# State outputs of both channel halves as one VectorE instruction of 1024 columns, and state inputs too where their PSUM banks are neighbours

## The chip, the cores and the metric

The kernel runs on one core of one Trainium2 chip. The metric is the device time of one execution in microseconds (us). A profile of one execution comes with it; its times count from the span's start. DVE is VectorE, ACT ScalarE, POOL GpSimd, PE TensorE (PEld its weight loads), SP the engine that issues DMAs.

## The reference, cut to what matters

Four sequences of 1024 tokens and 256 channels pass through two layers, each a recurrent mixer and a feed-forward network, with a layer norm after each. The change lies in the second layer's mixer, a selective state-space model with 16 states:

```python
dt  = softplus(ssm_params[..., -1:] * dt_proj_w[:, 0] + dt_proj_b)
dA  = exp(dt[..., None] * A)                       # decay, per channel, time, state
dBx = dt[..., None] * B_ssm[:, :, None, :] * x_conv[..., None]
def step(h, inp):
    dA_t, dBx_t, C_t = inp
    h = dA_t * h + dBx_t
    y_t = einsum('bdn,bn->bd', h, C_t)
    return (h, y_t)
```

For each of the 16 states n the kernel needs the product of `u` = dt * x with the row B(n) (the state's input), a scan over time, and the product of the scan with the row C(n) (the state's output); the 16 outputs are summed.

## The kernel before, in words

The work is cut into 8 chunks of T = 512 tokens (two to a sequence). Channels lie on the 128 partitions, in H = 2 halves side by side, so a full tensor of a chunk is 128x1024 and a half is 128x512, all in fp32. Five stages of different chunks run at once, a software pipeline written out by hand: `step(ahead, gate, prep, scan, tail)` of each engine gives the order of its instructions, and counting semaphores tie the engines together. Steps -1 to 2 and 7 to 10 are straight code; steps 3 to 6 are a loop of two turns of two steps, in which the values that a wait compares with are computed in registers. The scan stage works on chunk 0 in step 2, on chunks 1 to 4 in the loop, and on chunks 5, 6 and 7 in steps 7, 8 and 9.

In the scan stage each state n goes round like this:

- PE spreads row B(n) over the partitions with one matmul into a PSUM bank (`spread_B`, semaphore `B_mm`), and row C(n) into another (`spread_C`, `C_mm`). There are BRING = 3 banks of 512 columns. `spread_B(n+1)` goes into the bank of the first half's input, once that half has been scanned.
- ACT makes the decay `dA` of each half, 128x512 (`dA_ready`); four such halves are held.
- DVE `state_input` multiplies `u` by B(n), half by half, into two of the banks (`dBx_ready`). The second product overwrites B(n) itself.
- DVE `state_scan` runs one scan per half (`h_ready`). On a sequence's first chunk it starts from zero and, from state 2 on, also waits for POOL to have saved an earlier end value (`carry_saved`); on the second it starts from `carry`.
- DVE `state_output` multiplies each half of `hs` by C(n) into `hC` (`hC_ready`); POOL adds `hC` to `y` (`sum_states`, `y_sum`).

A half's instruction waits only for its own half: the first output half waits for the first scan, while the second scan runs. The next state's input waits for both output halves, since it writes the bank that held C(n).

Between the three DVE steps of a state the hand-made order puts other stages' instructions in some places. In a full step nothing stands between scan and output for the 12 states other than 2, 3, 10 and 15, and nothing between input and scan for states 1, 5, 7, 8, 10, 11 and 14 of the ten that the change can widen.

An instruction can carry one wait itself. Where the code asks for more, or where the instruction adds more than 1 to its semaphore, the built program puts the others on a wait instruction of its own just ahead of it (in the loop sometimes on a register instruction). In rows of program order below, the waits are named in the order in which they are met, so the last of several stands on the instruction itself; an instruction that adds 2 to its semaphore carries none.

Of the kernel before, what the change touches and what calls it, by code (L numbers as in the profile page):

```python
# [26 lines left out]
F32 = mybir.dt.float32  # L27
F32R = mybir.dt.float32r

P = 128  # L30
D = 256
H = D // P
L = 1024
NSEQ = 4
T = 512
# [4 lines left out]
NS = 16  # L40
# [4 lines left out]
NXK = LO + NX  # L45
UNITS = NS * H
HRING = 2
CRING = 4
ARING = 4
BRING = 3  # L50
# [18 lines left out]
def build(nc, xT, x, par, ffb, rows, gateT, outT, inT, xpT, opT, w1a, w2a, w1b, w2b, out):  # L69
    ctx = ExitStack()  # L70
    with ctx:
        def sb(name, shape, dt=F32):
            return ctx.enter_context(nc.sbuf_tensor(name, shape, dt))

        def bank(name):
            return ctx.enter_context(nc.psum_tensor(name, [P, T], F32))

        def sem(name):
            return ctx.enter_context(nc.semaphore(name))
# [3 lines left out]
        sel = sb("sel", [P, NX], F32R)  # L83
# [42 lines left out]
        stack = [sb(f"stack{n}", [P, T], F32R) for n in range(2)]  # L126
# [3 lines left out]
        u = [sb(f"u{n}", [P, H, T]) for n in range(2)]  # L130

        dA = sb("dA", [P, ARING, T])
        hs = sb("hs", [P, HRING, H, T])
        hC = sb("hC", [P, CRING, H, T])
# [17 lines left out]
        pA = [bank("pA0"), bank("pA1")]  # L152
        pM = bank("pM")
        pC = [bank("pC0"), bank("pC1")]
        pBC = [bank(f"pBC{n}") for n in range(BRING)]

        def B_bank(n):
            return pBC[2 * n % BRING]

        def C_bank(n):  # L160
            return pBC[(2 * n + 1) % BRING]

        def input_banks(n):

            return pBC[(2 * n - 1) % BRING], B_bank(n)


        names = """ident_zeroed ident_ready const_ready small_loaded xp_zeroed sel_ready
# [9 lines left out]
        S = {n: sem(n) for n in names}  # L178
# [34 lines left out]
        def num(ch):  # L213
            return PER_SEQ * ch[0] + ch[1]

        def first(ch):

            return isinstance(ch[0], int) and num(ch) == 0
# [55 lines left out]
        def _(pool):  # L274
# [94 lines left out]
            def sum_states(ch, n):  # L369

                c = num(ch)
                if n == 1 and not first(ch):
                    pool.wait_ge(S["yg_ready"], c)
                pool.wait_ge(S["hC_ready"], UNITS * c + H * n + H)
                if n > 1:
                    pool.wait_ge(S["y_sum"], ADDS * c + n - 1)
                so_far = hC[:, 0, :, :] if n == 1 else y[:]
                nc.gpsimd.tensor_tensor(y[:], so_far, hC[:, n % CRING, :, :], ALU.add).then_inc(S["y_sum"], 1)  # L378
# [9 lines left out]
            def step(ahead, gate, prep, scan, tail):  # L388
                if scan is not None:
                    save_carry(scan, 0)  # L390
                    save_carry(scan, 1)
                    sum_states(scan, 1)
# [4 lines left out]
                if scan is not None:  # L397
                    save_carry(scan, 2)
                    sum_states(scan, 2)
                    save_carry(scan, 3)  # L400
                    sum_states(scan, 3)
# [397 lines left out]
        def _(dve):  # L799
            V = nc.vector  # L800
# [158 lines left out]
            def state_input(ch, n):  # L959

                c = num(ch)
                if n == 0:
                    dve.wait_ge(S["u_ready"], c + 1)
                else:
                    dve.wait_ge(S["hC_ready"], UNITS * c + H * n)
                dve.wait_ge(S["B_mm"], NS * c + n + 1)
                for h in range(H):
                    V.tensor_tensor(input_banks(n)[h][:], u[ch[1]][:, h, :], B_bank(n)[:], ALU.mult).then_inc(S["dBx_ready"], 1)  # L968

            def state_scan(ch, n):  # L970
                q, p = ch
                c = num(ch)
                if p == 0 and n >= HRING:
                    dve.wait_ge(S["carry_saved"], NS * q + n + 1 - HRING)
                elif p == 1 and n < HRING:
                    dve.wait_ge(S["carry_saved"], NS * q + NS + n + 1 - HRING)
                for h in range(H):
                    k = H * n + h
                    dve.wait_ge(S["dBx_ready"], UNITS * c + k + 1)
                    dve.wait_ge(S["dA_ready"], UNITS * c + k + 1)  # L980
                    V.tensor_tensor_scan(hs[:, n % HRING, h, :], dA[:, k % ARING, :], input_banks(n)[h][:],  # L981
                                         0.0 if p == 0 else carry[:, n, h:h + 1], ALU.mult, ALU.add).then_inc(S["h_ready"], 1)

            def state_output(ch, n):
                c = num(ch)
                dve.wait_ge(S["C_mm"], NS * c + n + 1)

                if n >= CRING:
                    dve.wait_ge(S["y_sum"], ADDS * c + max(n - CRING, 1))
                elif not first(ch):  # L990
                    dve.wait_ge(S["y_sum"], ADDS * c + n + 1 - CRING)
                for h in range(H):
                    dve.wait_ge(S["h_ready"], UNITS * c + H * n + h + 1)
                    V.tensor_tensor(hC[:, n % CRING, h, :], hs[:, n % HRING, h, :], C_bank(n)[:], ALU.mult).then_inc(S["hC_ready"], 1)  # L994

            def readout(ch, gate):
                if gate is not None:
# [22 lines left out]
            def step(ahead, gate, prep, scan, tail):  # L1020
                if scan is not None:
                    state_input(scan, 0)
                if prep is not None:
                    history(prep)
                if scan is not None:
                    state_scan(scan, 0)
                    state_output(scan, 0)
                if prep is not None:
                    add_ffn0(prep, 0, tail)
                if scan is not None:  # L1030
                    state_input(scan, 1)
                    state_scan(scan, 1)
                    state_output(scan, 1)
# [4 lines left out]
                if scan is not None:  # L1038
                    state_input(scan, 2)
                if prep is not None:  # L1040
                    row_stats(LN_PREP, prep, x2[prep[1]])
                if scan is not None:
                    state_scan(scan, 2)
                if prep is not None:
                    row_moments(LN_PREP, prep)
                if scan is not None:
                    state_output(scan, 2)
# [112 lines left out]
        def _(pe):  # L1160
# [123 lines left out]

            def spread(dst, ch, row):

                return nc.tensor.matmul(dst[:], sel[0:NXK, row:row + 1].to_broadcast([NXK, P]), stack[ch[1]][0:NXK, :],  # L1287
                                        start=True, stop=True)

            def dt_row(ch):  # L1290
                pe.wait_ge(S["stack_ready"], num(ch) + 1)
                spread(pM, ch, 2 * NS).then_inc(S["s_mm"], 1)

            def spread_B(ch, n):
                c = num(ch)
                if n == 0:
                    pe.wait_ge(S["stack_ready"], c + 1)
                if not (first(ch) and n == 0):
                    pe.wait_ge(S["h_ready"], UNITS * c + H * (n - 1) + (1 if n else H))
                spread(B_bank(n), ch, n).then_inc(S["B_mm"], 1)  # L1300

            def spread_C(ch, n):
                c = num(ch)
                if n > 0:
                    pe.wait_ge(S["h_ready"], UNITS * c + H * n)
                elif not first(ch):
                    pe.wait_ge(S["hC_ready"], UNITS * c)
                spread(C_bank(n), ch, NS + n).then_inc(S["C_mm"], 1)

            def out_proj1(ch, prep):  # L1310
# [14 lines left out]
            def step(ahead, gate, prep, scan, tail):  # L1325
                if prep is not None:
                    down(0, prep, 1, 0)
                if scan is not None:
                    spread_B(scan, 1)
                    spread_C(scan, 1)  # L1330
# [7 lines left out]
                if scan is not None:  # L1338
                    spread_C(scan, 2)
# [9 lines left out]
                if scan is not None:  # L1349
                    spread_C(scan, 3)  # L1350
# [58 lines left out]
                if prep is not None:  # L1409
                    dt_row(prep)  # L1410
# [93 lines left out]
```

## Time and profile before

| | |
|---|---|
| median of 3 runs | 1121.71 us (1120.54 to 1122.82) |
| profiled execution, first to last instruction | 1118.2 us |
| DVE busy over that span | 911.4 us (82%), 1250 instructions |
| PE busy | 831.4 us (74%) |
| POOL busy | 688.4 us (62%) |
| ACT busy | 634.9 us (57%) |

For the profiled execution the profile gives the span; the median of the timed runs is 3.5 us above it, which is taken as the part outside the first and the last instruction. An instruction's time in the profile reaches from its start to its end; two neighbours on DVE can overlap by a little, so what an instruction costs is read from its start to the next one's start.

### The profile page before, as it was taken

The numbers are of one execution on the slowest core, as the hardware profiler recorded it, in microseconds if no ns is written. First come the engines' busy times: TensorE is split into PE (matmuls) and PEld (weight loads), VectorE is DVE, ScalarE is ACT, GpSimd is POOL, SyncE is SP. The second block draws the span as 40 slices with busy tenths as digits, with TensorE's granted clock in tenths as the row PEclk, the third lists the DMA queues.
The fourth block names the chain that finished last, engine by engine and source line by source line (L and its number), as shares of the span: only waits on it lengthen the run. The fifth ranks groups of instructions, "written<-read, shape, count | busy, mean of one in ns | idle before, by whom it ended". The sixth has DMA issues, their size and how long they took to land. (4 is left out here: it accounts for less than half of the span.)

```text
span 1118.2 us, 9795 instructions
## 1 busy us (share of the span) xinstructions
PE 831.4 (74%) x2536; PEld 501.1 (45%) x2536; DVE 911.4 (82%) x1250; ACT 634.9 (57%) x1016; POOL 688.4 (62%) x460
## 2 busy tenths in 40 slices
PE   2368469647877997798869986988788888269376
PEld 1126226223634664465436543656354645035144
DVE  0303227999999999999999999999999999999911
ACT  3533564747376756686668657766746376334221
POOL 2131373669755995689567967796749575845410
PEclk9779769767988998899889989999988889559678
DMA  8000000000000010001000000001000000000000
GB/s 300 0 19 19 0 20 19 1 19 0 1 1 0 1 57 1 1 1 58 1 0 0 23 34 0 0 0 38 1 1 1 19 1 1 19 1 0 19 1 19
DMA packets 9219, 19.42 MB, mean 17 GB/s; under 512 B 1360, under 2 KB 3920, under 8 KB 9168
## 3 DMA queue, kind: packets, MB, share of 16 engines
q1 hardware_dynamic: 9168, 18.88, 5.0%
q14 instruction: 36, 0.29, 0.1%
q8 instruction: 15, 0.25, 0.1%
HBM read 14.68 MB, written 4.19 MB: 17 GB/s over the span
## 5 line engine op out<-in xcount | busy, mean ns | idle before, releaser
L378 POOL TENSOR_TENSOR y<-y,hC 128x1024 f32<-128x1024 f32 x112 | 295.3, 2637 | 56.5 <-DVE hC L994 53.5
L1287 PE MATMUL pBC<-stack,sel 97*128 97x512 f32 x256 | 156.5, 626 | 119.5 <-DVE hs L981 116.2
L660 ACT ACTIVATE dA<-dt,A_neg 128x512 f32<-128x512 f32 x256 | 174.1, 718 | 121.3 <-DVE hs L981 110.6
L1174 PE MATMUL pC<-w,hT 128*128 128x256 f32 x1024 | 233.2, 382 | 5.9 <-ACT hT L584 5.8
L1174 PEld LDWEIGHTS pC<-w,hT 128*128 128x128 f32 x1024 | 194.6, 191 | 42.2 <-ACT hT L584 10.6
L968 DVE TENSOR_TENSOR pBC<-u,pBC 128x512 f32<-128x512 f32 x256 | 164.6, 688 | 19.9 <-PE pBC L1287 17.9
L994 DVE TENSOR_TENSOR hC<-hs,pBC 128x512 f32<-128x512 f32 x256 | 161.1, 670 | 0.1
L981 DVE TENSOR_TENSOR_SCAN hs<-dA,carry,pBC 128x512 f32<-128x512 f32 x128 | 156.4, 1264 | 0.0
L981 DVE TENSOR_TENSOR_SCAN hs<-dA,pBC 128x512 f32<-128x512 f32 x128 | 148.5, 1201 | 2.0 <-POOL carry L386 1.2
L584 ACT ACTIVATE hT<-pA,ffb_sb 128x512 f32<-128x512 f32 x128 | 86.9, 686 | 97.2 <-PE pA L1167 97.0
L1287 PEld LDWEIGHTS pBC<-stack,sel 97*128 97x128 f32 x256 | 53.0, 207 | 193.9 <-DVE hs L981 165.6
L1167 PE MATMUL pA<-x1T,w 128*128 128x512 f32 x256 | 127.1, 646 | 1.7 <-ACT x1T L576 1.4
L1167 PE MATMUL pA<-tg,w 128*128 128x512 f32 x256 | 120.9, 609 | 0.7 <-ACT tg L576 0.7
L1174 PE MATMUL pC<-out_w,st 128*128 128x256 f32 x128 | 46.9, 546 | 56.8 <-DVE st L903 56.8
L293 POOL TENSOR_TENSOR ve<-mv,eps_rows 128x4 f32<-128x4 f32 x32 | 8.4, 263 | 120.0 <-DVE mv L843 120.0
L1167 PEld LDWEIGHTS pA<-x1T,w 128*128 128x128 f32 x256 | 53.4, 210 | 63.8 <-issue 60.1
L326 POOL TENSOR_TENSOR yg<-yg,v 128x1024 f32<-128x1024 f32 x24 | 59.9, 2496 | 33.4 <-ACT v L611 33.4
L316 POOL TENSOR_TENSOR conv<-conv,yg 128x1024 f32<-128x1024 f32 x24 | 56.6, 2356 | 37.2 <-ACT yg L505 37.2
L562 ACT ACTIVATE x<-x,shift,rstd 128x256 f32<-128x256 f32 x96 | 49.8, 589 | 51.4 <-POOL shift L299 51.4
L1167 PE MATMUL pA<-conv,gate_w 128*128 128x512 f32 x128 | 60.0, 616 | 21.5 <-POOL conv L316 21.5
L1167 PEld LDWEIGHTS pA<-tg,w 128*128 128x128 f32 x256 | 49.9, 196 | 53.3 <-issue 50.0
L1174 PEld LDWEIGHTS pC<-out_w,st 128*128 128x128 f32 x128 | 36.0, 289 | 70.8 <-issue 40.1
(118 smaller groups left out, 1256.8 us busy)
## 6 DMA issues: line engine op xcount, KB each, us to landing
xt<-xT SPq DMA_DIRECT2D x8, 515.0 KB, 5.1
xtok<-x SPq DMA_DIRECT2D x8, 512.0 KB, 4.5
out<-x3b SPq DMA_DIRECT2D x8, 512.0 KB, 2.9
w<-w1a SPq DMA_DIRECT2D x1, 1024.0 KB, 9.0
w<-w2a SPq DMA_DIRECT2D x1, 1024.0 KB, 11.3
w<-w1b SPq DMA_DIRECT2D x1, 1024.0 KB, 9.1
w<-w2b SPq DMA_DIRECT2D x1, 1024.0 KB, 10.9
gate_w<-gateT SPq DMA_DIRECT2D x1, 512.0 KB, 6.9
```

Source lines behind the costliest of these rows:

```text
L316: nc.gpsimd.tensor_tensor(conv[:], conv[:], tap[:], ALU.add).then_inc(S["conv_sum"], 1)
L326: nc.gpsimd.tensor_tensor(cv[:], cv[:], v[:], ALU.add).then_inc(S["mconv_sum"], 1)
L378: nc.gpsimd.tensor_tensor(y[:], so_far, hC[:, n % CRING, :, :], ALU.add).then_inc(S["y_sum"], 1)
L562: nc.scalar.activation(rows[:, b, :], rows[:, b, :], ACT.Identity, bias=shift[n][:, b:b + 1], scale=rstd[n][:, b:b + 1]).then_inc(norm_rea ...
L584: nc.scalar.activation(hT[:, f, :], pA[f % 2][:], ACT.Relu, bias=ffb_sb[:, layer, f:f + 1]).then_inc(done, 1)
L660: nc.scalar.activation(dA[:, k % ARING, :], dt[:, h, :], ACT.Exp, scale=A_neg[:, h, n:n + 1]).then_inc(S["dA_ready"], 1)
L968: V.tensor_tensor(input_banks(n)[h][:], u[ch[1]][:, h, :], B_bank(n)[:], ALU.mult).then_inc(S["dBx_ready"], 1)
L981: V.tensor_tensor_scan(hs[:, n % HRING, h, :], dA[:, k % ARING, :], input_banks(n)[h][:], 0.0 if p == 0 else carry[:, n, h:h + 1], ALU.mul ...
L994: V.tensor_tensor(hC[:, n % CRING, h, :], hs[:, n % HRING, h, :], C_bank(n)[:], ALU.mult).then_inc(S["hC_ready"], 1)
L1167: mm = nc.tensor.matmul(dst, w[:, k, lo:lo + dst.shape[0]], src(k), start=k == 0, stop=k == H - 1)
L1174: mm = nc.tensor.matmul(dst[:, b * D:b * D + D], src(k, t0), w[:, k, :], start=k == 0, stop=k == nk - 1)
L1287: return nc.tensor.matmul(dst[:], sel[0:NXK, row:row + 1].to_broadcast([NXK, P]), stack[ch[1]][0:NXK, :], start=True, stop=True)
```

## The change

`state_output` becomes one instruction over 128x1024 that reads C(n) twice by a broadcast, and waits for both scans. `state_input` becomes one instruction where the bank of its first half lies just below the bank of its second; with three banks that is so for ten states of sixteen (all but 0, 3, 6, 9, 12 and 15), and there it adds 2 to `dBx_ready` at its end. The three banks are declared as one tensor, and `hC_ready` counts states, not halves.

```diff
-        pBC = [bank(f"pBC{n}") for n in range(BRING)]
+        pBC = ctx.enter_context(nc.psum_tensor("pBC", [P, BRING, T], F32))
...
         def input_banks(n):
 
-            return pBC[(2 * n - 1) % BRING], B_bank(n)
+            return (2 * n - 1) % BRING, 2 * n % BRING
...
-                pool.wait_ge(S["hC_ready"], UNITS * c + H * n + H)
+                pool.wait_ge(S["hC_ready"], NS * c + n + 1)
...
                 else:
-                    dve.wait_ge(S["hC_ready"], UNITS * c + H * n)
+                    dve.wait_ge(S["hC_ready"], NS * c + n)
                 dve.wait_ge(S["B_mm"], NS * c + n + 1)
-                for h in range(H):
-                    V.tensor_tensor(input_banks(n)[h][:], u[ch[1]][:, h, :], B_bank(n)[:], ALU.mult).then_inc(S["dBx_ready"], 1)
+                other, own = input_banks(n)
+                if other + 1 == own:
+                    V.tensor_tensor(pBC[:, other:own + 1, :], u[ch[1]][:], B_bank(n).unsqueeze(1).to_broadcast([P, H, T]),
+                                    ALU.mult).then_inc(S["dBx_ready"], H)
+                else:
+                    V.tensor_tensor(pBC[:, other, :], u[ch[1]][:, 0, :], B_bank(n), ALU.mult).then_inc(S["dBx_ready"], 1)
+                    V.tensor_tensor(pBC[:, own, :], u[ch[1]][:, 1, :], B_bank(n), ALU.mult).then_inc(S["dBx_ready"], 1)
...
-                for h in range(H):
-                    dve.wait_ge(S["h_ready"], UNITS * c + H * n + h + 1)
-                    V.tensor_tensor(hC[:, n % CRING, h, :], hs[:, n % HRING, h, :], C_bank(n)[:], ALU.mult).then_inc(S["hC_ready"], 1)
+                dve.wait_ge(S["h_ready"], UNITS * c + H * n + H)
+                V.tensor_tensor(hC[:, n % CRING, :, :], hs[:, n % HRING, :, :], C_bank(n).unsqueeze(1).to_broadcast([P, H, T]),
+                                ALU.mult).then_inc(S["hC_ready"], 1)
```

First place: DVE in the loop's first step, from the end of the gate stage's recurrence (L903) over state 7 to the input of state 8. Names: `pBC` are the three banks, `hs` the scans (this view names them SCALAR_TENSOR_TENSOR), `hC` the outputs. Before:

```order
L903 SCALAR_TENSOR_TENSOR st<-decay,st,tg 128x512
L966 REGISTER_ALU [waits hC_ready]
L968 TENSOR_TENSOR pBC<-u,pBC 128x512 [waits B_mm]
L968 TENSOR_TENSOR pBC<-u,pBC 128x512
L979 REGISTER_ALU
L981 SCALAR_TENSOR_TENSOR hs<-dA,carry,pBC 128x512 [waits dA_ready,dBx_ready]
L979 REGISTER_ALU
L981 SCALAR_TENSOR_TENSOR hs<-dA,carry,pBC 128x512 [waits dA_ready,dBx_ready]
L989 REGISTER_ALU [waits C_mm]
L994 TENSOR_TENSOR hC<-hs,pBC 128x512 [waits h_ready,y_sum]
L994 TENSOR_TENSOR hC<-hs,pBC 128x512 [waits h_ready]
```

The same place with the change:

```order
L903 SCALAR_TENSOR_TENSOR st<-decay,st,tg 128x512
L966 REGISTER_ALU [waits hC_ready]
L969 TENSOR_TENSOR pBC<-u,pBC 128x1024 [waits B_mm]
L984 REGISTER_ALU
L986 SCALAR_TENSOR_TENSOR hs<-dA,carry,pBC 128x512 [waits dA_ready,dBx_ready]
L984 REGISTER_ALU
L986 SCALAR_TENSOR_TENSOR hs<-dA,carry,pBC 128x512 [waits dA_ready,dBx_ready]
L994 REGISTER_ALU [waits C_mm]
L998 TENSOR_TENSOR hC<-hs,pBC 128x1024 [waits h_ready,y_sum]
```

Nothing changed its place; each pair became one row, and the first scan and the output now wait for the instruction directly ahead of them instead of for the one before that.

Second place: DVE in the straight code at the end, chunk 7, two states with nothing between their steps. Before:

```order
L994 TENSOR_TENSOR hC<-hs,pBC 128x512 [waits h_ready]
L968 TENSOR_TENSOR pBC<-u,pBC 128x512 [waits B_mm,hC_ready]
L968 TENSOR_TENSOR pBC<-u,pBC 128x512
L981 SCALAR_TENSOR_TENSOR hs<-dA,carry,pBC 128x512 [waits dA_ready,dBx_ready] x2
L994 TENSOR_TENSOR hC<-hs,pBC 128x512 [waits h_ready,y_sum,C_mm]
L994 TENSOR_TENSOR hC<-hs,pBC 128x512 [waits h_ready]
L968 TENSOR_TENSOR pBC<-u,pBC 128x512 [waits B_mm,hC_ready]
```

The same place with the change:

```order
L998 TENSOR_TENSOR hC<-hs,pBC 128x1024 [waits h_ready,y_sum,C_mm]
L969 TENSOR_TENSOR pBC<-u,pBC 128x1024 [waits B_mm,hC_ready]
L986 SCALAR_TENSOR_TENSOR hs<-dA,carry,pBC 128x512 [waits dA_ready,dBx_ready] x2
L998 TENSOR_TENSOR hC<-hs,pBC 128x1024 [waits h_ready,y_sum,C_mm]
L969 TENSOR_TENSOR pBC<-u,pBC 128x1024 [waits B_mm,hC_ready]
```

Here the wait for `hC_ready`, which stood on the first input half, moved onto the wait instruction ahead of the wide input.

## Rows read from the trace of the kernel before

**Rows 1.** The profile's page, part 1: busy us of each engine.

```profile
PE 831.4 (74%) x2536; PEld 501.1 (45%) x2536; DVE 911.4 (82%) x1250; ACT 634.9 (57%) x1016; POOL 688.4 (62%) x460
```

**Rows 2.** Busy time by stretch: length, then PE, PEld, DVE, ACT, POOL.

```profile
0.00:176.00 176.00, 95.41 (x252) 53.03 (x253) 43.58 (x67) 86.46 (x140) 61.69 (x51) 0.82 0.18 57
176.00:1060.00 884.00, 697.61 (x2165) 422.80 (x2163) 860.48 (x1162) 537.60 (x859) 620.26 (x401) 0.88 0.03 10
```

**Rows 3.** DVE's waits in 176 to 1062 us: total, times, longest.

```profile
DVE pBC L968 <- PE pBC L1287: 17.9, 11, 4.2
DVE yg L1000 <- POOL y L378: 2.5, 1, 2.5
DVE inj L936 <- POOL inj L360: 1.7, 1, 1.7
```

**Rows 4.** Groups of DVE instructions: busy us, mean ns, idle before.

```profile
L968 DVE TENSOR_TENSOR pBC<-u,pBC 128x512 f32<-128x512 f32 x256 | 164.6, 688 | 19.9 <-PE pBC L1287 17.9 <-DVE u L955 0.2
L994 DVE TENSOR_TENSOR hC<-hs,pBC 128x512 f32<-128x512 f32 x256 | 161.1, 670 | 0.1
L981 DVE TENSOR_TENSOR_SCAN hs<-dA,carry,pBC 128x512 f32<-128x512 f32 x128 | 156.4, 1264 | 0.0
```

**Rows 5.** DVE timeline, states 8 and 9 of chunk 3: start, length (equal neighbours merged).

```profile
589.91 2.44 DVE L981 TENSOR_TENSOR_SCAN hs<-dA,carry,pBC 128x512 f32<-128x512 f32 x2
592.27 1.26 DVE L994 TENSOR_TENSOR hC<-hs,pBC 128x512 f32<-128x512 f32 x2
593.45 1.22 DVE L923 SCALAR_TENSOR_TENSOR v<-v,yg 128x1024 f32<-128x1024 f32 x1
594.59 1.28 DVE L968 TENSOR_TENSOR pBC<-u,pBC 128x512 f32<-128x512 f32 x2
595.78 2.44 DVE L981 TENSOR_TENSOR_SCAN hs<-dA,carry,pBC 128x512 f32<-128x512 f32 x2
```

**Rows 6.** DVE timeline, chunk 0's gate stage.

```profile
30.22 0.69 DVE L859 TENSOR_SCALAR decay<-decay 128x1024 f32<-128x1024 f32 x1 [21.97 <-ACT decay L523]
31.02 2.46 DVE L867 TENSOR_TENSOR_SCAN st<-decay,st,clip 128x512 f32<-128x512 f32 x2
33.51 1.22 DVE L873 TENSOR_TENSOR decay<-st 128x1024 f32<-128x1024 f32 x1
34.65 0.69 DVE L878 TENSOR_SCALAR inj<-inj 128x1024 f32<-128x1024 f32 x1
35.37 0.69 DVE L883 TENSOR_SCALAR inj<-inj 128x1024 f32<-128x1024 f32 x1
...
40.66 1.23 DVE L895 SCALAR_TENSOR_TENSOR tg<-tg,inj 128x1024 f32<-128x1024 f32 x1 [3.46 <-ACT inj L545]
41.99 2.46 DVE L903 TENSOR_TENSOR_SCAN st<-decay,st,tg 128x512 f32<-128x512 f32 x2
```

**Rows 7.** DVE timeline, chunk 7, output followed by the next input.

```profile
1001.39 1.26 DVE L994 TENSOR_TENSOR hC<-hs,pBC 128x512 f32<-128x512 f32 x2
1002.68 1.29 DVE L968 TENSOR_TENSOR pBC<-u,pBC 128x512 f32<-128x512 f32 x2
1003.89 2.45 DVE L981 TENSOR_TENSOR_SCAN hs<-dA,carry,pBC 128x512 f32<-128x512 f32 x2
1006.25 1.26 DVE L994 TENSOR_TENSOR hC<-hs,pBC 128x512 f32<-128x512 f32 x2
```

**Rows 8.** The same in the loop, states 11 and 12 of chunk 3.

```profile
610.75 1.26 DVE L994 TENSOR_TENSOR hC<-hs,pBC 128x512 f32<-128x512 f32 x2
612.14 1.29 DVE L968 TENSOR_TENSOR pBC<-u,pBC 128x512 f32<-128x512 f32 x2
```

**Rows 9.** Timeline of DVE, then PE, around state 8's input in chunk 3.

```profile
576.79 5.99 DVE L903 TENSOR_TENSOR_SCAN st<-decay,st,tg 128x512 f32<-128x512 f32 x2
...
586.24 1.25 DVE L994 TENSOR_TENSOR hC<-hs,pBC 128x512 f32<-128x512 f32 x2
588.71 1.29 DVE L968 TENSOR_TENSOR pBC<-u,pBC 128x512 f32<-128x512 f32 x2 [1.22 <-PE pBC L1287]
...
582.83 5.61 PE L1174 MATMUL pC<-out_w,st 128*128 128x256 f32 x16 [5.77 <-DVE st L903]
588.09 0.58 PE L1287 MATMUL pBC<-stack,sel 97*128 97x512 f32 x1
```

**Rows 10.** Timeline after chunk 7's last output.

```profile
1057.23 1.26 DVE L994 TENSOR_TENSOR hC<-hs,pBC 128x512 f32<-128x512 f32 x2
1058.57 2.34 POOL L378 TENSOR_TENSOR y<-y,hC 128x1024 f32<-128x1024 f32 x1 [2.51 <-DVE hC L994]
1060.94 1.22 DVE L1000 SCALAR_TENSOR_TENSOR yg<-y,zz 128x1024 f32<-128x1024 f32 x1 [2.45 <-POOL y L378]
```

More of the change, by code:

```diff
@@ L154, in build @@
         pC = [bank("pC0"), bank("pC1")]
-        pBC = [bank(f"pBC{n}") for n in range(BRING)]
+        pBC = ctx.enter_context(nc.psum_tensor("pBC", [P, BRING, T], F32))
         def B_bank(n):
-            return pBC[2 * n % BRING]
+            return pBC[:, 2 * n % BRING, :]
         def C_bank(n):
-            return pBC[(2 * n + 1) % BRING]
+            return pBC[:, (2 * n + 1) % BRING, :]
         def input_banks(n):
-            return pBC[(2 * n - 1) % BRING], B_bank(n)
+            return (2 * n - 1) % BRING, 2 * n % BRING
         names = """ident_zeroed ident_ready const_ready small_loaded xp_zeroed sel_ready
@@ L980, in state_scan @@
                     dve.wait_ge(S["dA_ready"], UNITS * c + k + 1)
-                    V.tensor_tensor_scan(hs[:, n % HRING, h, :], dA[:, k % ARING, :], input_banks(n)[h][:],
+                    V.tensor_tensor_scan(hs[:, n % HRING, h, :], dA[:, k % ARING, :], pBC[:, input_banks(n)[h], :],
                                          0.0 if p == 0 else carry[:, n, h:h + 1], ALU.mult, ALU.add).then_inc(S["h_ready"], 1)
@@ L1285, in spread @@
             def spread(dst, ch, row):
-                return nc.tensor.matmul(dst[:], sel[0:NXK, row:row + 1].to_broadcast([NXK, P]), stack[ch[1]][0:NXK, :],
+                return nc.tensor.matmul(dst, sel[0:NXK, row:row + 1].to_broadcast([NXK, P]), stack[ch[1]][0:NXK, :],
                                         start=True, stop=True)
@@ L1291, in dt_row @@
                 pe.wait_ge(S["stack_ready"], num(ch) + 1)
-                spread(pM, ch, 2 * NS).then_inc(S["s_mm"], 1)
+                spread(pM[:], ch, 2 * NS).then_inc(S["s_mm"], 1)
             def spread_B(ch, n):
@@ L1306, in spread_C @@
                 elif not first(ch):
-                    pe.wait_ge(S["hC_ready"], UNITS * c)
+                    pe.wait_ge(S["hC_ready"], NS * c)
                 spread(C_bank(n), ch, NS + n).then_inc(S["C_mm"], 1)
```

## The prediction

> **What bounds the kernel now.** I read the page's busy line first, then the busy time by stretch. Over the whole span DVE is the busiest engine, but only at 82% [rows 1]. The stretches say where the rest is: before 176 us DVE is busy for 43.6 of 176 us, while the pipeline fills; from 176 to 1060 us, which is the whole scan stage of all eight chunks, it is busy for 860.5 of 884 us, and PE for 697.6 [rows 2]. DVE is the bound there. Its waits in that stretch are few, and the largest group is state inputs that wait for PE's spread of B, 17.9 us in 11 waits [rows 3]. After the last state output all is serial: POOL adds the last state in 2.34 us, and DVE starts the readout right after it [rows 10]. So a nanosecond more on DVE between 176 and 1057 us is one more at the end, except where it falls into one of those waits. The changed instructions all lie in that stretch: 256 input halves of 688 ns and 256 output halves of 670 ns [rows 4].
>
> **How DVE instructions follow each other.** Everything here turns on three distances, which the timeline gives.
> - *No wait, or one met earlier.* L873 starts at 33.51 and lasts 1.22, L878 starts at 34.65: 0.08 us before the end of the one ahead [rows 6]. The same between scans and outputs (589.91 + 2.44 = 592.35 against 592.27), and between inputs and scans (594.59 + 1.28 = 595.87 against 595.78) [rows 5]. So in the kernel before, an output that follows its scans directly starts 0.08 early, because its first half waits for a scan that ended over 1 us ago; a scan starts 0.09 before the second input half ends.
> - *Wait on the instruction itself for the one directly ahead.* L878 starts at 34.65 and lasts 0.69, L883, which reads its result, starts at 35.37: 0.03 after the end. L873 behind the scans of L867: 31.02 + 2.46 = 33.48 against 33.51, 0.03 too [rows 6]. An input directly behind its output: 1001.39 + 1.26 = 1002.65 against 1002.68, 0.03 [rows 7].
> - *The same wait on a wait instruction ahead.* L867 waits so for L859: 30.22 + 0.69 = 30.91 against 31.02, 0.11. L903 for L895: 41.89 against 41.99, 0.10 [rows 6]. In the loop, where a register instruction stands between as well, 610.75 + 1.26 = 612.01 against 612.14, 0.13 [rows 8].
>
> So a wait for the instruction directly ahead costs 0.03 + 0.08 or 0.09 = 0.12 us if it is on the instruction (rounding up by what two decimals hide), and 0.10 + 0.08 or 0.09 = 0.19 us on a wait instruction, against none.
>
> **The change, part by part.**
> - *128 output pairs become one.* A pair takes 592.27 to 593.45 = 1.18 us from start to start; an instruction of 1024 columns, all in SBUF, takes 593.45 to 594.59 = 1.14 [rows 5]. The trace has no wide one with a PSUM operand. The bounds: 1.14 from that row, and 1.18, no gain at all. I take 1.135, since L873's pitch is the same 1.14 and the halves with PSUM operands show no more than 0.60 each, like any others. 0.045 x 128 = -5.8 us.
> - *80 input pairs (10 states x 8 chunks) become one.* 594.59 to 595.78 = 1.19 [rows 5], against the same 1.135: 0.055 x 80 = -4.4 us. The 208 saved issues are thus worth 10.2 us.
> - *Outputs that follow the scans directly.* In the program order these are 12 states a chunk in chunks 0 to 5, 14 in chunk 6 and 16 in chunk 7: 102. The wait for `h_ready` has now to see the scan directly ahead, and in all of them it stands on the wait instruction. 102 x 0.19 = +19.4 us. In the other 26 an instruction of another stage lies between (four BN_AGGR, L867, L951) and covers it: nothing.
> - *Scans that follow a wide input directly.* Seven a chunk in chunks 0 to 5, 8 in chunk 6 and 9 in chunk 7: 59. In 44 the wait for `dBx_ready` is on the scan: 44 x 0.12 = +5.3. In 15 (straight code where the scan also waits for a saved carry) it is on the wait instruction: 15 x 0.19 = +2.9. The other 21 are covered by BN_STATS, L878 or L936.
> - *Wide inputs that follow their output directly.* That wait is there already, 0.03 [rows 7]. An instruction that adds 2 carries no wait, so in the 14 such places of the straight code it moves to the wait instruction, 0.10: 14 x 0.07 = +1.0. In the loop the only such place is state 8, which waits for PE anyway.
> - *The other engines.* PE's `spread_B(n+1)` still goes on the first scan, ACT's decays on each scan, and POOL's sum needed both halves before; none gets more to do but some register instructions. Nothing. Queued behind DVE's later output are the next input and POOL's sum; POOL is idle for 264 of 884 us [rows 2] and takes it.
>
> Sum: -10.2 + 19.4 + 5.3 + 2.9 + 1.0 = +18.4 us.
>
> **What the waits give back.** State 8's input waits for B(8), which PE issues behind the output projection, which waits for L903: 586.24 + 1.25 = 587.49 to 588.71 in chunk 3 [rows 9]. Between L903 and that wait lie the input, scans and output of state 7, which get longer by (0.12 - 0.055) + (0.19 - 0.045) = 0.21 us while PE's work does not move. Of the 11 waits for B in all, 6 are of this kind; I give 0.2 us to each of the 11, and to the one of L936 for POOL [rows 3]: -2.4 us. Net +16.0.
>
> The profiled span 1118.2 becomes 1134.2; the median stands 3.5 us above the span, so 1121.7 + 16.0 = 1137.7, 1.4% slower.
>
> **A rule that speaks against this.** The rows say that two dependent neighbours on DVE cost 0.11 to 0.21 us more than independent ones [rows 6, 8]. The Trainium skill says otherwise (VectorE: DVE Perf Modes, Rules for kernel authors, and The DRAIN you can't avoid): minimize the number of operations, not semaphores, since eight chained copies took as long with a semaphore after each as with one at the end. By that rule only the saving would be left, the first rival below. The same skill puts the overhead of a DVE instruction at about 60 ns on SBUF and about 125 ns on PSUM (Perfetto Trace Analysis, Optimizing Scalar/DVE Operations); by an estimate from that page the 208 issues would be worth 12 to 26 us. The trace does not bear that out: beside a half's 0.59 us from start to start, the other 512 columns of a wide one add 1.14 - 0.59 = 0.55, so an issue is worth some 0.04 to 0.05 [rows 5].
>
> **The rivals.**
> - *Faster: the waits cost nothing, as each half's own wait does now.* DVE would start the wide output early, behind the scan, as it does now, and -10.2 us would be left: 1111.5. Against it stand all the pairs of rows 6, where a dependent instruction never starts before the end of the one ahead; it decides from the point where the wait costs less than 0.06 us a place (10.2 over the 175 places). 5%.
> - *The wait instruction adds nothing over the wait itself behind long work*, since the sequencer has decoded the rest meanwhile: 161 places x 0.12 = 19.3, less 10.2 and about 2 given back: +7, 1129. For it: only two straight-code pairs show 0.10 to 0.11. 15%.
> - *Dearer.* In the loop the distance is 0.13 as at 612.14 [rows 8], for outputs and scans alike, and the wide form gains nothing over a pair (bounds above): 48 outputs x 0.03 and 28 scans x 0.10 add 4.2, the lost saving up to 10: up to 1152, as a middle 1145. 12%.
> - *The delay is swallowed*: PE's waits for the first scan are so long already (PE is busy 698 of 884 us) that they take none of it; but if ACT, POOL or PE were the true bound at many places, DVE would show more waits than the 24 us of 884 that rows 2 leave. Within 0.2% (2.2 us, about what a measurement of this kernel can tell): 3%.
> - My forecast, 1137.7, its own range 1133 to 1142: 65%.
>
> **How the numbers follow.** The low end, 1129, is the case of the cheap wait instruction, the high end, 1145, the middle of the dear case; outside lie the faster rival, the swallowed delay and the dear case's upper half, together under 2 in 10. Faster: 0.05; within 0.2%: 0.03; slower: 0.92.
>
> **What the profile of the changed kernel would show.** DVE with 208 fewer instructions (1250 to 1042). The wide output at 1.20 to 1.24 us each, the wide input the same, with 1.13 to 1.15 from start to start where the next does not wait. In the timeline a wide output behind scans starting 0.10 after their end, and a scan behind a wide input 0.03 after it in the loop. A plain round of one state in chunk 7 (input, scans, output), 1001.39 to 1006.25 = 4.86 us before [rows 7], at about 5.1. The waits for B at state 8 shorter by 0.2 us. I am wrong if the wide output starts before the scan's end, or if the wide form takes less than 1.1 us from start to start, which would mean that a PSUM operand carries a price of its own that the halves pay twice.

## The result and the profile after

The changed kernel takes 1141.61 us (median of 4, 1140.78 to 1141.78) against 1121.55 for the kernel before in the same session (median of 4): a ratio of 1.0181, 95% interval 1.0166 to 1.0195, or 20 us slower. The forecast was 1137.7 us, range 1129 to 1145, with 0.92 on slower. The profiled execution spans 1140.0 us against 1118.2. Every run whose span is listed is 1.8 us longer than that span, so the part outside the first and the last instruction is 1.8 us and not 3.5; the forecast added the same part before and after, and does not hang on it.

The changed kernel's page, part 1, which answers to [rows 1]:

```profile
PE 837.0 (73%) x2536; PEld 501.0 (44%) x2536; DVE 916.0 (80%) x1042; ACT 635.9 (56%) x1016; POOL 688.4 (60%) x460
```

DVE has its 208 instructions less, and is busy for 4.6 us more. Busy time by stretch, which answers to [rows 2]:

```profile
0.00:176.00 176.00, 94.81 (x246) 52.09 (x247) 43.59 (x67) 85.13 (x138) 60.37 (x51) 0.82 0.17 57
176.00:1080.00 904.00, 703.69 (x2171) 423.57 (x2170) 864.84 (x954) 539.91 (x861) 620.14 (x400) 0.88 0.03 10
```

The first 176 us are the same to 0.01 us of DVE time. The scan stage now ends near 1080 where it ended near 1060, and DVE is idle for 39 us of it where it was for 24. So 4.4 us of the loss are busy time and 15.6 are distance between instructions. From the first state input to the end of the last output it is 881.8 us before and 902.2 after. What follows that output is 59.7 us in both. Ahead of the stage the changed kernel's profiled run is 1.3 us later, in code that the change leaves alone; with that the spans differ by 21.8 us where the medians differ by 20.1. The groups, which answer to [rows 4]:

```profile
L998 DVE TENSOR_TENSOR hC<-hs,pBC 128x1024 f32<-128x1024 f32 x128 | 155.6, 1216 | 12.3
L969 DVE TENSOR_TENSOR pBC<-u,pBC 128x1024 f32<-128x1024 f32 x80 | 97.7, 1221 | 16.7 <-PE pBC L1292 15.5 <-DVE hC L998 0.2
L972 DVE TENSOR_TENSOR pBC<-u,pBC 128x512 f32<-128x512 f32 x48 | 33.1, 689 | 5.7 <-PE pBC L1292 4.2 <-DVE u L955 0.2
```

The outputs, which had 0.1 us of idle time ahead of them, have 12.3, with no releaser named: that is the scan right ahead on the same engine. The wide forms last 1216 and 1221 ns, no more than the wide ones in SBUF did (1.22 in [rows 5]). The timeline shows the distances, first in the loop, then in the straight code of chunk 0, then in that of chunk 7 (start, length):

```profile
617.87 1.22 DVE L969 TENSOR_TENSOR pBC<-u,pBC 128x1024 f32<-128x1024 f32 x1
619.13 2.45 DVE L986 TENSOR_TENSOR_SCAN hs<-dA,carry,pBC 128x512 f32<-128x512 f32 x2
621.68 1.22 DVE L998 TENSOR_TENSOR hC<-hs,pBC 128x1024 f32<-128x1024 f32 x1
623.03 0.70 DVE L972 TENSOR_TENSOR pBC<-u,pBC 128x512 f32<-128x512 f32 x1
...
214.46 1.22 DVE L969 TENSOR_TENSOR pBC<-u,pBC 128x1024 f32<-128x1024 f32 x1
215.77 2.33 DVE L986 TENSOR_TENSOR_SCAN hs<-dA,pBC 128x512 f32<-128x512 f32 x2
218.23 1.22 DVE L998 TENSOR_TENSOR hC<-hs,pBC 128x1024 f32<-128x1024 f32 x1
219.37 1.22 DVE L888 SCALAR_TENSOR_TENSOR tg<-tg,conv 128x1024 f32<-128x1024 f32 x1
...
1015.46 1.22 DVE L998 TENSOR_TENSOR hC<-hs,pBC 128x1024 f32<-128x1024 f32 x1
1016.77 1.23 DVE L969 TENSOR_TENSOR pBC<-u,pBC 128x1024 f32<-128x1024 f32 x1
1018.04 2.45 DVE L986 TENSOR_TENSOR_SCAN hs<-dA,carry,pBC 128x512 f32<-128x512 f32 x2
1020.62 1.22 DVE L998 TENSOR_TENSOR hC<-hs,pBC 128x1024 f32<-128x1024 f32 x1
```

A scan behind a wide input starts at 619.13, 0.04 after its end at 619.09, where the wait is on the scan; at 215.77, 0.09 after, where it is on a wait instruction. A wide output starts 0.10 after its scans in the loop (621.68 against 619.13 + 2.45 = 621.58), where the wait instruction holds one wait, and 0.13 after in the straight code (218.23 against 218.10), where it holds two. Over the whole trace these are 46 outputs with one wait there, at 0.103 to 0.105, and 56 with two, at 0.132 to 0.134. The wide input behind its output, whose wait moved to the wait instruction, starts 0.09 after it (1016.77 against 1016.68). A round in chunk 7, from output to output, takes 5.16 (1015.46 to 1020.62), where it took 4.86 and some 5.1 were forecast. Where nothing is waited for, the wide output costs 1.14 from start to start (218.23 to 219.37).

Summed over every DVE instruction from 175 us on, from its start, its end and the next one's start (an end-to-start distance counts as negative where they overlap), the two traces differ as follows. The third column is the forecast's term.

| | before to after, us | forecast |
|---|---|---|
| distance scan to output, 102 places | -8.1 to +12.2 = **+20.4** | +19.4 |
| distance input to scan, 95 places, 59 of them changed | -8.4 to -0.4 = **+7.9** | +8.2 |
| distance output to input | +0.7 | +1.0 |
| outputs themselves (length, less overlap inside a pair) | -5.4 | -5.8 |
| inputs themselves | -5.1 | -4.4 |
| L923 (v), 7 instructions | +9.65 | none |
| L895, L936, L941, L951, L955, L878 | -8.1 | none |
| waits of over 0.2 us | +0.7 | -2.4 |
| all that is left | -0.3 | |
| sum | +20.5 | +16.0 |

So the forecast had two things wrong: it had nothing for L923, which became twice as long, and for the others, which became shorter, and it had the waits wrong. L923 belongs to the stage that prepares the next chunk and only runs between the instructions of the scans; below, its chunk is that of the scans around it. Its group before, then after:

```profile
L923 DVE SCALAR_TENSOR_TENSOR v<-v,yg 128x1024 f32<-128x1024 f32 x8 | 11.2, 1400 | 8.5 <-ACT v L620 8.5
```
```profile
L923 DVE SCALAR_TENSOR_TENSOR v<-v,yg 128x1024 f32<-128x1024 f32 x8 | 20.8, 2606 | 8.5 <-ACT v L620 8.5
```

POOL's timeline at L923 of chunk 3 shows what it meets. Before (L923 from 593.45 to 594.67, [rows 5]):

```profile
593.59 3.30 POOL L339 TENSOR_TENSOR x<-x,rows_sb 128x1024 f32<-128x1024 f32 x1 [2.90 <-ACT x L556]
```

After, POOL and then DVE:

```profile
601.33 2.36 POOL L339 TENSOR_TENSOR x<-x,rows_sb 128x1024 f32<-128x1024 f32 x1 [2.91 <-ACT x L556]
```
```profile
596.51 1.23 DVE L969 TENSOR_TENSOR pBC<-u,pBC 128x1024 f32<-128x1024 f32 x1 [1.50 <-PE pBC L1292]
...
601.47 3.30 DVE L923 SCALAR_TENSOR_TENSOR v<-v,yg 128x1024 f32<-128x1024 f32 x1
```

Before, L923 was first by 0.14 us and lasted 1.22 while POOL's instruction took 3.30. After, POOL's was first by 0.14 us; it took 2.36 (to 603.69), and L923 lasted until 604.77, 1.08 us after POOL's end. Over all the long cases of L923, L895, L936 and L941 in these traces the length is 1.08 us plus the overlap with a POOL instruction that started earlier. Whoever starts second waits. L923 changed sides in chunks 1 to 5, all five in which it had been just ahead of L339, by 0.27 to 0.29 us in four of them and by 1.0 in chunk 2. The Trainium skill has this as a rule (SBUF — State Buffer, Who interferes with whom): a VectorE instruction with two SBUF inputs and a GpSimd one that reads SBUF exclude each other, and the order of issue decides who stands. The traces agree: the one that came second took 3.30 us, L923 in place of 1.22 or POOL's in place of 2.36.

The traces also show why so little was enough. Both instructions follow state 8's input at a distance of their own. POOL's L339, which waits for ACT, starts 4.81 to 4.89 us after that input in chunks 1 to 5 before. L923 stands behind the input, scans and output of state 8, and starts 4.62 or 4.74 us after it (588.71 to 593.45 in chunk 3), so it led by 0.07 to 0.27. With the change that round is 0.22 to 0.25 us longer (596.51 to 601.47 is 4.96), while POOL starts 4.79 to 4.82 after the input, but for chunk 2, where it is 4.08: there DVE itself came late to the input, whose wait for B(8) was 0.19 us in place of 1.98.

A later v also delays the x projection on PE and with it B(10): the waits of L969 for PE now come in 14 places, and those behind BN_STATS at state 10 are new, one each in chunks 1 to 5 (0.3 to 1.9 us).

### The profile page after: what moved, and what is told of

Its sections match the earlier page's. It is cut to its first block and busy times, and to the rows that moved or that the text cites. A ratio compares the mean times of both kernels' runs of the same rounds, so it can differ in the third digit from the quotient of the medians.

```text
span 1140.0 us, 9659 instructions
## 1 busy us (share of the span) xinstructions
PE 837.0 (73%) x2536; PEld 501.0 (44%) x2536; DVE 916.0 (80%) x1042; ACT 635.9 (56%) x1016; POOL 688.4 (60%) x460
## 5 line engine op out<-in xcount | busy, mean ns | idle before, releaser
L1292 PE MATMUL pBC<-stack,sel 97*128 97x512 f32 x256 | 153.0, 614 | 121.5 <-DVE hs L986 119.2
L998 DVE TENSOR_TENSOR hC<-hs,pBC 128x1024 f32<-128x1024 f32 x128 | 155.6, 1216 | 12.3
L986 DVE TENSOR_TENSOR_SCAN hs<-dA,pBC 128x512 f32<-128x512 f32 x128 | 148.7, 1203 | 3.1 <-ACT dA L660 1.5
L969 DVE TENSOR_TENSOR pBC<-u,pBC 128x1024 f32<-128x1024 f32 x80 | 97.7, 1221 | 16.7 <-PE pBC L1292 15.5
```

The source lines that it names most:

```text
L969: V.tensor_tensor(pBC[:, other:own + 1, :], u[ch[1]][:], B_bank(n).unsqueeze(1).to_broadcast([P, H, T]), ALU.mult).then_inc(S["dBx_ready"], H)
L998: V.tensor_tensor(hC[:, n % CRING, :, :], hs[:, n % HRING, :, :], C_bank(n).unsqueeze(1).to_broadcast([P, H, T]), ALU.mult).then_inc(S["hC ...
L1292: return nc.tensor.matmul(dst, sel[0:NXK, row:row + 1].to_broadcast([NXK, P]), stack[ch[1]][0:NXK, :], start=True, stop=True)
```

## The experiments

Each run is set against runs of the kernel before on the same chip; the medians of that kernel were 1120.5 us (the first four), 1121.0 (the next four) and 1120.1 (the last three). The change itself was timed in a session of its own, so where a run is compared with it, each is taken by its difference from its own kernel before (+20.1 us for the change). Terms are read from the trace of one run each.

**The waits without the width.** The kernel before, with the first output half waiting for both scans:

```diff
-                    dve.wait_ge(S["h_ready"], UNITS * c + H * n + h + 1)
+                    dve.wait_ge(S["h_ready"], UNITS * c + H * n + H)
```

> The kernel before, with one thing changed: the first output half waits for both scans, as the wide output does; both halves stay 512 columns wide. Theory A (the loss is the price of waiting for the scan directly ahead): 102 outputs start 0.10 to 0.13 us after their scan's end instead of 0.08 before it, 102 x 0.20 = +20 us, about 1141. Rival B (the loss comes from the wide instructions themselves, their two PSUM banks or the broadcast): nothing is wide here, so 1121 to 1123.

Measured: 1141.91 us, ratio 1.0164 (1.0113 to 1.0215); three of the four runs at 1141.6 to 1142.6, one at 1131.4. The distance scan to output went up by 20.4 us in the sum, as in the change. Its timeline in chunk 7:

```profile
1023.21 2.45 DVE L981 TENSOR_TENSOR_SCAN hs<-dA,carry,pBC 128x512 f32<-128x512 f32 x2
1025.79 1.28 DVE L994 TENSOR_TENSOR hC<-hs,pBC 128x512 f32<-128x512 f32 x2
```

1025.79 against 1025.66, 0.13 after the end. A loss as large as the change's is there with no wide instruction at all: rival B is out. That the two are equal is chance: this run has neither the input's waits (+7.9 us) nor the saved issues (-10.5), and its output halves cost 2.6 us more than before. L923 was long here as well (2348 ns on the mean), which the expectation did not hold: the round of state 8 is 0.21 to 0.25 us longer, and L923 changed sides in four of the five chunks.

**The same for the inputs.** The kernel before, with the first scan of the ten states waiting for both input halves:

```diff
-                    dve.wait_ge(S["dBx_ready"], UNITS * c + k + 1)
-                    dve.wait_ge(S["dA_ready"], UNITS * c + k + 1)
+                    both = n % BRING and h == 0
+                    if both and not isinstance(q, int):
+                        dve.wait_ge(S["dA_ready"], UNITS * c + k + 1)
+                        dve.wait_ge(S["dBx_ready"], UNITS * c + k + 2)
+                    else:
+                        dve.wait_ge(S["dBx_ready"], UNITS * c + k + (2 if both else 1))
+                        dve.wait_ge(S["dA_ready"], UNITS * c + k + 1)
```

> The kernel before, with one thing changed: in the ten states whose input the change widens, the first scan waits for both input halves; the halves stay 512 wide. Theory A: 59 scans that follow their input directly start 0.03 (on the instruction, 44) or 0.09 to 0.10 (15) after its end instead of 0.09 before, +7.9 us, about 1129. Rival B: 1121 to 1123.

Measured: 1125.25 us, ratio 1.0044 (1.0028 to 1.0061), 5 us where 8 were expected. The distance input to scan went up by 7.9 us in the sum, exactly the term; 3.4 us of waits over 0.2 us went away, and collisions with POOL about cancelled.

**Outputs wide alone**, with the inputs left in halves (`if False:` in the place of `if other + 1 == own:`).

> The change with outputs wide and all inputs in halves. Theory A: the 102 waits at 0.20 less 128 saved issues at 0.043, +20.4 - 5.4 = +15 us against the kernel before, about 1136.5. If width itself were slow, it would stand above the kernel whose first output half only waits for both scans; by theory A it stands 5.4 us below it.

Measured: 1126.7 us, ratio 1.0058 (1.0041 to 1.0075). That is 6 us slower and not 15. The terms are there (scan to output +20.2, outputs -5.5), but the round of state 8 is only 0.15 to 0.18 us longer, so L923 changed sides in one chunk only (mean 1640 ns); the other colliding instructions became 7.5 us shorter, and the waits 3.3 us. The direct terms were right, the total was missed by the collisions.

**Ten inputs wide alone**, with the outputs in halves as before.

> The change with ten states' inputs wide and all outputs in halves. Theory A: +7.9 for the waits, -5.1 for 80 saved issues, +0.7 for the wait that moves to a wait instruction: +3.5 us, about 1125, and 5 us below the kernel in which the first scan only waits for both input halves. With the outputs-wide run it should add up to the whole change, unless the collisions with GpSimd differ: 15 + 3.5 = 18.5 of 20.

Measured: 1120.01 us, ratio 0.9999 (0.9989 to 1.0008): no change, where 3.5 us were expected. Terms: input to scan +7.9, inputs -5.2, output to input +0.4; waits -1.5 and collisions -1.6 make up for them. The round of state 8 is only 0.07 us longer, and L923 did not change sides in any chunk. The two halves of the change do not add up: 6 and 0 us against 20.

**Wide only where it is covered.** An instruction of another stage stands between in all the places that stay wide (26 outputs, 21 inputs; a wide output adds 2 to `hC_ready`, which counts halves again):

```diff
-                if other + 1 == own:
+                if covered:
...
+                if covered:
+                    dve.wait_ge(S["h_ready"], UNITS * c + H * n + H)
+                    V.tensor_tensor(hC[:, n % CRING, :, :], hs[:, n % HRING, :, :], C_bank(n).unsqueeze(1).to_broadcast([P, H, T]),
+                                    ALU.mult).then_inc(S["hC_ready"], H)
+                    return
```

> Wide only where another stage's instruction stands between: outputs of states 2, 3, 10 and 15, inputs of states 2, 4 and 13, in the steps where that stage is there (26 outputs, 21 inputs). Theory A: no wait is laid open, so only the saved issues are left, 26 x 0.043 + 21 x 0.064 = 2.5 us faster than the kernel before, about 1119. Rival B (the wide form costs): slower than before. A shift of collisions with GpSimd can add or take 2 us.

Measured: 1123.32 us median of 12, ratio 1.0008 (0.9996 to 1.0021). The runs fall into two groups, five at 1118.7 to 1119.3 and seven at 1123.1 to 1124.1; the profiled one has a span of 1116.8, 1.4 below the kernel before. Of this 1.4, 1.1 lie ahead of the scan stage, in code that the edit leaves alone. The saved issues are there in its trace (outputs -1.8, inputs -1.5, scan to output +0.1), but the collisions with POOL cost 1.7 us more and the waits 0.9, so that the stage gained only 0.3 us. Of the second group there is no profile. Its runs list a mean granted TensorE clock of 0.856 to 0.857, the first group's 0.863; whether that is a cause or follows from another one stays open.

**Where the wait stands.** The change, with the wait for both scans on the output itself:

```diff
+                apart(dve)
                 dve.wait_ge(S["h_ready"], UNITS * c + H * n + H)
```

`apart` adds one to a semaphore that nobody reads, as a separate instruction that takes the waits named before it.

> The change, with the wait for both scans on the wide output itself: a semaphore instruction ahead of it takes the waits for C and for the sums. Theory A with a price for where the wait stands: 102 starts move from 0.12 on the mean to 0.03 after the scan's end, 102 x 0.09 = 9 us faster than the change, about 1132.5. Rival (the distance is the time that a finished scan needs to be seen, wherever the wait stands): 1141.

Measured: 1131.88 us, ratio 1.0096 (1.0082 to 1.0111), +10.9 us against the change's +20.1, so 9 us faster than the change. Chunk 7:

```profile
1010.94 2.45 DVE L986 TENSOR_TENSOR_SCAN hs<-dA,carry,pBC 128x512 f32<-128x512 f32 x2
1013.43 1.22 DVE L999 TENSOR_TENSOR hC<-hs,pBC 128x1024 f32<-128x1024 f32 x1
```

1013.43 against 1013.39, 0.04 after the end. The sum of these distances fell by 8.6 us; L923's 3.4 us less and the other collisions' 3.4 more cancel. So of the 0.20 us of an output's wait 0.08 is the place of the wait and 0.12 the dependence.

**L923 moved.** The change, with the v activation ahead of state 8's output:

```diff
                     state_scan(scan, 8)
-                    state_output(scan, 8)
                 if prep is not None:
                     mconv_silu(prep)
                 if scan is not None:
+                    state_output(scan, 8)
```

> The change, with one instruction moved: the v activation of the next stage (L923) stands between scan and output of state 8 instead of behind the output. In the change it takes 2.6 us on the mean where it took 1.4, since GpSimd's weighting of x starts just ahead of it. Theory C (the rest of the result is this collision and what follows from it, the later x projection and B(10)): L923 back at 1.2 to 1.4 us, no wait for B(10), output 8 covered: 8 to 11 us faster than the change, about 1132. Rival: the collision moves to another instruction and nothing is gained beyond the covered output, 1 us.

Measured: 1124.46 us, ratio 1.0033 (1.002 to 1.0046), 17 us faster than the change: more than expected. L923 is at 1203 ns in all chunks (-11.2 us against the change), and the waits over 0.2 us fell by 7.3 us, B(10)'s among them.

**Both edits together.**

> The two edits before this together: the wait on the wide output itself and L923 ahead of output 8. If they are independent, 9 + 9 = 18 us faster than the change, about 1123.5, still not faster than the kernel before.

Measured: 1120.65 us, ratio 0.9995 (0.9986 to 1.0004): level with the kernel before, 3 us better than expected. All 208 issues are saved here and some 19 us of exposed distance are left (scan to output +11.6, input to scan +7.8).

**The collision alone.** The change, with VectorE's order untouched, and POOL's weighting of x1 (L339) waiting for v:

```diff
+                if prep is not None:
+                    pool.wait_ge(S["v_ready"], num(prep) + 1)
                 pool.wait_ge(S["o_scaled"], TB * (c + 1))
```

> The change, with GpSimd's weighting of x1 (the first instruction of the gate stage's residual) made to wait until L923 has ended; VectorE's order is untouched. Theory C (L923's 2.6 us is a collision with that GpSimd instruction, and the wait for B(10) and part of the other waits follow from the late v): L923 back at 1.2 us in chunks 1 to 5, 9.7 us less, and some 3 of the waits less: about 1129. Rival (L923 is slow because of the phase or of something else): 1141, or slower by GpSimd's later start.

Measured: 1126.34 us, ratio 1.0061 (1.0046 to 1.0075), +6.2 us against the change's +20.1: 14 us faster by making POOL wait. Its L923 (L925 there) and POOL in chunk 3:

```profile
593.82 1.22 DVE L925 SCALAR_TENSOR_TENSOR v<-v,yg 128x1024 f32<-128x1024 f32 x1
```
```profile
595.11 2.36 POOL L341 TENSOR_TENSOR x<-x,rows_sb 128x1024 f32<-128x1024 f32 x1 [4.34 <-DVE v L925]
```

L923 fell by 11.1 us and the waits by 4.5 against the change, while the direct terms stayed (20.4, 7.9, -5.5, -5.1). The waits at state 10 in chunks 1 to 5 are gone. That shows the cause of L923's length and of those waits.

**L923 moved in the kernel before.**

> The kernel before, with L923 moved between scan and output of state 8. Theory C: the collision hardly exists there, only in chunk 0 (L923 at 2.65), so it gains 1.6 us on L923 and what PE's waits for B(10) and B(8) give back by the earlier v, up to 5; the input of state 9 then follows its output directly, +1. Together 0 to 6 us faster, about 1117. Rival (moving L923 helps only where it covers a wait): same as before, 1121.

Measured: 1117.57 us, ratio 0.998 (0.997 to 0.999): 2.5 us faster than the kernel before. L923 -1.6, waits -2.4, output 8 and input 9 +1.4.

**Covered and moved.** Wide only where covered, output 8 among them, and L923 moved.

> Both ideas on the kernel before: wide only where another stage's instruction stands between (now output 8 too), and L923 ahead of output 8. The saved issues give 3.6 us, the move of L923 what it gives in the kernel before: about 1114, faster than both kernels by theory A with C.

Measured: 1118.69 us median of 12 (1113.38 to 1120.07), ratio 0.9979 (0.9966 to 0.9991). It beats both kernels, but by no more than the moved L923 alone: in the profiled run (1119.18 us) the saved issues are there (outputs -2.4, inputs -1.5), but collisions other than L923's cost 2.4 us more and waits 1.3. Two of the twelve runs took 1113.4 us, at a mean granted clock of 0.871 where most of the others had 0.862 or 0.863; no trace shows what they did differently.

## Why the prediction was right

- **The bound.** DVE in the scan stage sets the time: the 904 us of it grew by what DVE's distances and lengths grew, and what follows the last output is the same to 0.1 us. Right.
- **The saved issues**, -10.2 us: -10.5 in the trace, and -5.4 to -5.6 and -5.0 to -5.2 in every experiment that has all of either. The wide form with a PSUM operand costs the same 1.14 us from start to start as the one in SBUF, which was the choice between the bounds.
- **The exposed waits**, 102 at 0.19 and 59 at 0.12 or 0.19: +20.4 and +7.9 for forecasts of 19.4 and 8.2. The experiment with the waits and without the width has the same +20.4. Small misses inside: with two waits on the wait instruction the output starts 0.13 after the end and not 0.10, and a scan so released 0.09 after. The direct terms of the table sum to +18.5, for a forecast of +18.4.
- **What the waits give back**, -2.4 us: this is the term that failed, in sign. The forecast had every wait for B shrink by 0.2. State 8's six did fall by 2.4 us in sum, but by 0.5 to 1.8 in four chunks, and they grew by 0.3 and 0.8 in the other two; and 4.0 us of new waits at state 10 appeared behind the late v. In all the waits grew by 0.7.
- **The other engines**, "nothing": wrong as a step. The longer way through the scan stage moved DVE against POOL, and L923 came to start just behind POOL's weighting of x instead of just ahead of it: +9.65 us, with -8.1 us at other instructions that met POOL later. As a whole it was off by little (+1.5 us), but by accident: in the run that makes POOL wait for v, with the same direct terms, the total is 14 us less. So the sum of direct terms was right for its reasons, and the total landed within its range in part by luck: with L923's change of sides prevented it was +6.2 us, which added to 1121.6 gives 1127.8, below the range's low end of 1129.
- **The faster rival** (waits cost nothing): against it all 161 places. The Trainium skill's rule on operations and semaphores (VectorE: DVE Perf Modes, Rules for kernel authors) does not hold here, where one instruction had hidden the other's completion. The rival of a cheap wait instruction is out too; the experiment that moves the wait measures 0.08 us for its place. The dear case put 0.13 in the loop, for outputs and scans alike: there it was 0.10 for 44 of 48 outputs and 0.03 to 0.04 for the scans; the 0.13 stands at 56 of the 102 outputs, nearly all in the straight code.

## What to carry to other kernels

On an engine that bounds the kernel, two half-size instructions in front of a dependent one are not waste: the second half hides the completion of the first. Here a merge saved 0.04 to 0.06 us and exposed 0.12 (wait on the instruction) or 0.20 (wait on a separate instruction), so it can pay only where another instruction stands between; count such places in the program order before merging. Even there no run showed a gain of its own: 47 such merges gave a ratio of 1.0008 (0.9996 to 1.0021). If a dependence has to be exposed, put its wait on the dependent instruction itself. When a small change on VectorE moves the time by far more or less than its terms, look for an instruction with two SBUF operands that meets GpSimd, and read how far ahead of it or behind it starts: here a lead of 0.07 to 0.27 us was lost to a round 0.22 us longer, at 2 us a place.

## What was not expected of the hardware

- L923 against POOL's L339: 0.14 us of difference in start decided whether DVE took 1.22 or 3.30 us. With POOL's L339 held until L923 had ended, the kernel was 6.2 us slower than the kernel before and not 20.1.
- With the wait on a wait instruction with two waits in it, an output started 0.13 us after the end of its scans, with one 0.10; the wait on the instruction itself 0.03 to 0.04, after a scan of 1.26 us as after an instruction of 0.69.
- Three variants had two groups of run times 3 to 11 us apart with the same program (1118.7 to 1119.3 and 1123.1 to 1124.1; 1131.4 and 1141.6 to 1142.6; 1113.4 and 1116.7 to 1120.1), where the kernel before stayed within 3.3 us on one chip. No trace holds the other group of any, so the cause is open.
